# Giving the source-code rows of a graph kernel semaphores of their own

## The edit

Rows of chunk c raise one of three semaphores by the quad that they belong to; they no longer raise the slot's semaphore, so the piece alone does. The one-hots of a quad wait once, for its rows. The three semaphores had counted the stores of the split table and go on from that count, which `rows_in` adds; in layer two it also adds the counts of layer one. TensorE's own waits on the slot semaphore stay, with half the count. Apart from this, the wait for the last adds of a short loop stands inside the loop.

```diff
--- before.py
+++ after.py
@@ -55,6 +55,7 @@
 RT = 6
 QC = 4
 USTEP = 15
+NQUAD = -(-NG * NB // QC)
 KO, KU, KR, KH, KP = 3, 2, 3, 4, 4
 OWNED = 16384
 KD, KX = 6, 4
@@ -292,6 +293,7 @@
         q_ot, q_oh, q_ga, q_ev, q_ap, q_z = sems("q_ot", "q_oh", "q_ga", "q_ev", "q_ap", "q_z")
         q_tc = sems(*[f"q_tc{n}" for n in range(RT)])
         q_sp = sems(*[f"q_sp{n}" for n in range(RU)])
+        q_rb = q_sp[0:3]
         x_l, x_a, x_d = sems("x_l0", "x_l1", "x_l2", "x_l3"), sem("x_a"), sem("x_d")
         q_ew, q_yt, q_st = sems("q_ew", "q_yt", "q_st")
         s_k, s_q, s_zr, s_ini, s_f0, s_p0, s_bg, s_fix = sems(
@@ -351,11 +353,20 @@
 
         def parts_in(c):
 
-            return 32 * (c // RT + 1)
+            return 16 * (c // RT + 1)
 
         def pairs_in(c):
 
-            return 32 * (-(-(NG * NH - c % RT) // RT) + c // RT + 1)
+            return 16 * (-(-(NG * NH - c % RT) // RT) + c // RT + 1)
+
+        def row_chunks(u):
+
+            return 2 * (u // 3 + 1) - (u == NQUAD - 1) * (NG * NH % 2)
+
+        def rows_in(n, u):
+
+            last = NQUAD - 1 - (NQUAD - 1 - u) % 3
+            return 16 * (units(u % 3) + n * row_chunks(last) + row_chunks(u))
 
         def cell_bank(k):
 
@@ -453,7 +464,7 @@
                     eng.wait_ge(q_ga, (c - RT + 1) * HB)
                 if part == 0:
                     eng.wait_ge(q_rs, 16 * (g + 1))
-                code_rows(RB0[:, c % RT, :], g, 0, part, q_tc[c % RT])
+                code_rows(RB0[:, c % RT, :], g, 0, part, q_rb[c // 2 % 3])
                 b = part * HB
                 eng.dma_start(TC[c % RT].rearrange("p b c w -> p b (c w)"), t0parts[:, b:b + HB, :])\
                    .then_inc(q_tc[c % RT], 16)
@@ -505,7 +516,7 @@
                 g, part = c // NH, c % NH
                 if c >= RT:
                     eng.wait_ge(d_ga, (c - RT + 1) * HB)
-                code_rows(RB1[:, c % RT, :], g, 1, part, q_tc[c % RT])
+                code_rows(RB1[:, c % RT, :], g, 1, part, q_rb[c // 2 % 3])
                 b = part * HB
                 eng.dma_start(TC1[c % RT], t1cells[:, b:b + HB, :]).then_inc(q_tc[c % RT], 16)
                 if c == 1:
@@ -1314,8 +1325,7 @@
                 eng.tensor_tensor(to, to, PS[:, 4, 0:DW], ALU.add).then_inc(q_z, 1)
 
             def quad_hots(u):
-                for c in range(2 * u, min(2 * u + 2, NG * NH)):
-                    eng.wait_ge(q_tc[c % RT], parts_in(c))
+                eng.wait_ge(q_rb[u % 3], rows_in(0, u))
                 if u >= 3:
                     eng.wait_ge(q_ga, QC * (u - 2))
                 for t in range(2):
@@ -1653,7 +1663,7 @@
                         if s >= 1:
                             add(s - 1)
                     next_section(n, p)
-                eng.wait_ge(l_acc[n], P * (2 * NSB) + 2 * BANKS)
+                    eng.wait_ge(l_acc[n], r2 + (2 * NSB + 2 * BANKS))
                 eng.sem_inc(l_end[n], 1)
 
             sums(0, passes0(eng))
@@ -1773,8 +1783,7 @@
                     eng.tensor_tensor(to, to, PS[:, s % 2, D + q * W:D + (q + 1) * W], ALU.add).then_inc(m_ib, 1)
 
             def quad_hots1(u):
-                for c in range(2 * u, min(2 * u + 2, NG * NH)):
-                    eng.wait_ge(q_tc[c % RT], pairs_in(c))
+                eng.wait_ge(q_rb[u % 3], rows_in(1, u))
                 if u >= 3:
                     eng.wait_ge(d_ga, QC * (u - 2))
                 eng.tensor_scalar(OT1[:, u % 3, :], RB1Q[:, u % 3, :], PCODE[:, 0:1], None, ALU.is_equal)\
```

## What the kernel has to compute

```python
edge_index = jnp.stack([src, dst])
deg = jnp.maximum(jax.ops.segment_sum(jnp.ones(dst.shape, jnp.float32), dst, num_segments=12500), 1.0)
deg_isqrt = deg ** (-0.5)
h = jnp.maximum(_layernorm(x, axis=-1), 0.0)
x = x + _L0_gnn_ref(h, edge_index, edge_type_2, ...)
h = jnp.maximum(_layernorm(x, axis=-1), 0.0)
x = x + _L1_gnn_ref(h, deg_isqrt, edge_weight, ..., src, dst)
return x

# L0: relu(segment_sum(where(type == 0, X[src] @ Wd.T + bd, X[src] @ Wc.T + bc), dst) + X @ Ws.T + bs)
# L1: segment_sum(h[src] * e[:, None], dst), with
#     e = (tanh(p_dst[dst] + p_src[src] + b) + yn) * 0.5 * d[dst] * d[src]
```

## Where the time went without the edit

| | |
|---|---|
| measured time | 5357.81 us |
| span of the profiled execution | 5342.8 us |
| PE / DVE / ACT / POOL busy | 83% / 86% / 65% / 71% |
| mean DMA rate | 197 GB/s |

### Profiler output for the unedited kernel

One profiled execution on the slowest core, in us unless ns is written; L12 is line 12 of the kernel. 1 busy time (PEld: TensorE's weight loads), 2 busy tenths in 40 slices (PEclk: granted clock), 3 DMA queues, 4 the chain that ended last, 5 costly groups with the idle time before them and its releaser, 6 DMA issues.

```text
span 5342.8 us, 127360 instructions
## 1 busy us (share of the span) xinstructions
PE 4455.7 (83%) x31712; PEld 3279.1 (61%) x31712; DVE 4603.0 (86%) x16293; ACT 3460.1 (65%) x12013; POOL 3817.1 (71%) x3917
## 2 busy tenths in 40 slices
PE   6588998989989888999867888888888888888886
PEld 4356666666666666666545666666666666666664
DVE  6888888888888888888677999999999999999997
ACT  5567777777777776777545665666666666666663
POOL 6777777777677776777725777777777777777774
PEclk9589999999999999999989999999999999999998
DMA  7777877878877777878866555655555555555556
GB/s 258 241 225 243 256 244 246 253 244 253 248 236 250 244 243 242 250 242 253 278 209 158 141 140 138 144 143 141 141 142 139 142 143 142 141 143 140 141 142 167
DMA packets 840072, 1053.69 MB, mean 197 GB/s; under 512 B 140570, under 2 KB 629182, under 8 KB 838846
## 3 DMA queue, kind: packets, MB, share of 16 engines
q1 hardware_dynamic: 706323, 784.94, 49.5%
q0 software_dynamic: 123392, 256.90, 19.0%
q10 hardware_dynamic: 9642, 3.71, 0.3%
HBM read 983.90 MB, written 61.12 MB: 196 GB/s over the span
## 4 chain that ended last, share of the span: by engine, by line
POOL 32%; issue 11%; PE 3%; DVE 3%; DMA 2%; ACT 0%; SPq 0%; DVEq 0%; ACTq 0%; POOLq 0%
POOL G L590 32%; PE PS L1116 1%; DMA HTB<-t0s 1%; PE PS L1107 0%; DMA NX<-t0s 0%; DVE OHF L1217 0%; PE PS L973 0%; DMA out<-OWF 0%; DMA HTB<-ini 0%; DVE ST L1206 0%; PE PS L961 0%; DMA OWF<-in_x 0%; DMA G<-t,IDX 0%; PE PS L933 0%; DVE G L1671 0%
## 5 line engine op out<-in xcount | busy, mean ns | idle before, releaser
L590 POOL DMA_INDIRECT G<-t,IDX x3840 | 3722.5, 969 | 1321.7 <-issue 1137.1
L730 ACT ACTIVATE OHF<-PS 128x384 bf16<-128x384 f32 x2058 | 1010.8, 491 | 517.6 <-PE PS L961 483.6
L973 PE MATMUL PS<-CDST,OHF 128*128 128x256 bf16 x6174 | 1019.7, 274 | 121.0 <-DVE CDST L1332 72.2
L822 ACT ACTIVATE ST<-PS,MV 128x1 f32<-128x1 f32 x2058 | 533.5, 259 | 627.5 <-DVE BB L1794 291.8
L973 PEld LDWEIGHTS PS<-CDST,OHF 128*128 128x128 bf16 x6174 | 594.8, 98 | 459.1 <-ACT OHF L730 123.7
L1107 PE MATMUL PS<-HTB,NX 128*128 128x129 f32 x4116 | 856.9, 291 | 13.3 <-DVE NX L1780 10.9
L1107 PEld LDWEIGHTS PS<-HTB,NX 128*128 128x128 f32 x4116 | 766.7, 197 | 163.2 <-issue 59.0
L841 ACT ACTIVATE OWF<-PS,ST 128x128 f32<-128x128 f32 x2058 | 737.8, 359 | 0.2
L1116 PE MATMUL PS<-CDST,OWF 128*128 128x256 f32 x1648 | 571.7, 430 | 168.4 <-ACT OWF L841 123.0
L833 ACT ACTIVATE ST<-ST,BASE 128x1 f32<-128x1 f32 x2058 | 587.0, 285 | 2.3
L1322 DVE TENSOR_SCALAR NX<-YN,PCODE 128x512 bf16<-128x512 int16 x1030 | 341.3, 373 | 282.7 <-issue 191.4
(11 more groups left out here) (237 smaller groups left out, 8121.9 us busy)
## 6 DMA issues: line engine op xcount, KB each, us to landing
HTB<-t SPq DMA_DIRECT2D x1029, 132.0 KB
HTB<-t0s SPq DMA_DIRECT2D x344, 384.0 KB
OWF<-t0s SPq DMA_DIRECT2D x343, 384.0 KB
NX<-t0s SPq DMA_DIRECT2D x342, 384.0 KB
YN<-rows SPq DMA_DIRECT2D x1029, 64.0 KB
NX<-rows SPq DMA_DIRECT2D x1029, 64.0 KB
G<-t,IDX POOLq DMA_INDIRECT x3840
t0s<-HTB SPq DMA_DIRECT2D x25, 384.0 KB, 3.5
```

Source lines behind the costliest of these rows:

```text
L590: eng.indirect_dma_start(out=G[:, k:k + width], out_offset=None, in_=table, in_offset=bass.IndirectOffsetOnAxis(ap=at, axis=0)).then_inc(s ...
L730: eng.activation(X0[:, k % KX, :, :].rearrange("p n w -> p (n w)"), PS[:, cell_bank(k), 0:384], ACT.Identity).then_inc(q_ev, 1)
L822: eng.activation(TH1[:, k % KW1:k % KW1 + 1], cell_slot(k)[:, D:D + 1], ACT.Tanh, bias=PDE[:, g % 2, b:b + 1]).then_inc(d_th, 1)
L973: ins = eng.matmul(PS[:, 4, 0:DW], X0[:, k % KX, n, :], CD0[:, k % KD, :], start=b == 0 and n == 0, stop=b == NB - 1 and n == 2)
```

## On the chip

Faster: a run takes 2.5% less time than it did.

The changed kernel takes 5224.12 us (median, 5219.37 to 5234.26) against 5358.03 us: a ratio of 0.9754, 95% interval 0.9735 to 0.9773, or 134 us less. The profiled executions differ by 110.4 us (spans 5342.8 and 5232.4). About 7 us of the 24 us between these figures are a late start: the first gather began at 108.5 us in the profiled execution after, at 101.0 us before, ahead of anything that was changed. The profiled execution before was also a short one: 23 later executions of that kernel have spans from 5346.5 to 5367.8 us. So the traces and the late start account for some 118 of the 134 us, and the rest is not traced to a part of the kernel.

The account below looks back on a forecast made before the run. GpSimd's gathers were taken to set the pace, its 151.5 us of strip-sum waits bounding any gain; these shrink to some 55 us, so 5357.8 - 97 = 5261 us, range 5212 to 5335 us.

Parts of the forecast that it names:

- the unnamed idle time was a wait for landings: Ahead of VectorE's source one-hots, 191.4 us of idle time without a named end was read as waiting for transfers to land.
- at only this place: A 1.5 us wait (191.4 over 126) found only ahead of the source one-hots was held to be no dispatch cost.
- The second layer gains nothing: Second gather stage: GpSimd sets the pace almost alone, VectorE's one-hots hardly wait, so the new semaphores give nothing.
- TensorE gets few new stalls: TensorE still waits for pieces, but needs one several cells after the one-hots were asked for, so few new stalls come.
- 220 of the 273.5 us that VectorE waits ahead of its source one-hots go: First stage: waiting for rows alone removes perhaps 220 of VectorE's 273.5 us idle (191.4 unnamed, 82.1 for table pieces).
- 55 of the 151.5 us that GpSimd waits for strip sums stay: First stage: with VectorE running ahead, GpSimd's 151.5 us of waits for TensorE's strip sums shrink to some 55 us.
- the sum of 97 us: Whole kernel: the forecast saving, taken from 5357.8 us to give 5261 us.
- The other side: Stalls move to TensorE, 90% busy, while row landings still hold VectorE: 5392 us; slower by over 0.2% had chance 0.04.

## Looking back

### Why the prediction was right, with two of its terms mis-sized

**Cause.** In layer one VectorE held its source one-hots until the second table piece of a quad had landed, though it needs only the source codes, which go out ahead of that piece. The late one-hots held TensorE, TensorE held the slots of GpSimd's gather ring, and GpSimd, which paces the kernel, stood still for 151.5 us, all of it in layer one. After the change it was 0.9 us. With the wait for the rows alone the kernel takes 5224.1 us instead of 5358.0. With the wait for that second piece put back in layer one, and all else of the change kept, it took 5358.5 us; with the wait for the first piece put back instead, 5225.5 us.

**That the unnamed idle time was a wait for landings: right.** Ahead of the one-hots 191.4 us of idle time, 126 times 1.5 us, had no named end. Putting back the second piece's wait brought back 181.6 us in 120 waits. That such a wait stood "at only this place" was not so: ahead of the scores of layer two VectorE has 77.6 us of idle time without a named end, in 94 waits. By the kernel's text the scores wait for GpSimd's gathers, so landings are at work there too.

**The second layer gains nothing: right.** From its first source one-hots to its last gather it takes 2423.0 us before and 2422.9 after, with 398 and 399 gathers in the 500 us from 3500 to 4000 us.

**TensorE gets few new stalls: right.** The gathering matmuls, which still wait for the pieces, have 4.0 us of idle time ahead of them after the change and 8.7 us before.

**220 of the 273.5 us that VectorE waits ahead of its source one-hots go: wrong.** The page, which counts waits for TensorE too, has 282.7 us there before and 162.9 us after, so 120 us went, and 158.3 us of waits for rows stand there. The prediction reckoned only with the 1.6 us that the 384 KB of a piece need at 248 GB/s, and put the landing of the row itself at nothing; but a row took 4.3 and 5.2 us to land where the chain shows it. VectorE asked sooner and waited for that instead.

**55 of the 151.5 us that GpSimd waits for strip sums stay: the term of the sum that was mis-sized.** 0.9 us stayed. The prediction gave no working for the 55 us. VectorE kept more of its idle time than expected, and yet GpSimd lost all of its own. A likely reason, not tested by itself: the ring holds five steps, and TensorE needed to win back only the 18 us per 400 us by which GpSimd lagged. What is shown is that VectorE's remaining waits cost nothing: with the rows sent a quad earlier they fell from 158.3 to 2.0 us, and the time stayed at 5223.2 us, with TensorE waiting 132.2 us for gathers to land. So the sum of 97 us became 119.5 us (151.5 - 0.9 us of waits, less 31.1 us of issue time that the gathers which no longer wait now have ahead of them), and 134 us in the medians. The 31.1 us were not in the sum of the prediction; leaving them out and keeping the 55 us partly cancelled, and so did expecting too much of VectorE and too little of GpSimd. That the forecast came this near is in part luck.

**The other side, that the stalls move to TensorE and the kernel takes 5392 us: did not come**, as the idle time ahead of the gathering matmuls shows. By the kernel's text the one-hots of a quad are made a quad ahead of its gathers, which leaves a piece that time to land.

The Trainium skill, Perfetto Trace Analysis, section DMA Instruction — SWDGE (GPSIMD), says that the interval shown for such a gather is the making of its descriptors and not the moving of the data. The trace agrees: a gather is 0.94 us on GpSimd (median), and its issue-to-landing time before the change was 2.5 us (median). It is the 0.94 us and the 0.30 us between, not the 2.5 us, that add up to the pace of one gather per 1.26 us in layer two.

### What to carry to other kernels

Let each consumer wait on a semaphore that only what it reads can raise: with a semaphore shared by a small transfer and a larger one behind it, the reader of the small one waits until the large one has landed. To price such a wait, don't use the idle time where it stands, but the idle time that it causes on the engine that sets the pace, less what that engine spends between two instructions even without the wait (here 151.5 us, less 31.1 us), and set as the limit the point where that engine has no waits left. Past this point, more of the same is worth nothing: sending the rows a quad earlier took away nearly all of the 158.3 us that VectorE still waited, and the kernel took 5223.2 us where it had taken 5224.1.

### What was not expected of the hardware

- Waiting for both pieces and the rows (three semaphores for these inputs) took 5376.4 us, waiting for the second piece and the rows 5358.5 us, though the second piece is sent after the first. With both, 53.1 us of idle time ahead of the one-hots ended with TensorE's gathers, against 13.7 us with the second piece alone. The kernel before waited for the rows and both pieces too, by two semaphores, and took 5358.0 us, so the 18 us go with the third semaphore and not with the first piece's landing. This is inferred, as no run changed the number of semaphores alone, and how the third one costs time is open.
- Six times the bytes took well under twice the time. With the second piece waited for again, the chain near the end of layer one passes through both kinds of transfer, four of rows (64 KB, 4.2 to 5.6 us) and seven of pieces (384 KB, 4.7 to 6.9 us) between 2540 and 2680 us. The shortest and the longest of each:

```profile
2558.88 5.58 DMA YN<-rows
...
2585.99 6.89 DMA NX<-t0s
2599.23 4.69 DMA NX<-t0s
...
2647.52 4.20 DMA YN<-rows
```
